# A convolution stage: one addition moves from GpSimd to VectorE, and one tile's variance from VectorE to ScalarE

**Profile.** The page is one execution under the profiler, slowest core; times in us unless marked ns, Lnnn a source line. Parts: engine busy times, 40 slices in busy tenths (PEclk is TensorE's granted clock), DMA queues, the critical chain, the costliest instruction groups (busy, mean ns, idle before and its releaser), DMA issues. The chain is left out here.

```text
span 5534.1 us, 75548 instructions
## 1 busy us (share of the span) xinstructions
PE 4918.6 (89%) x23936; PEld 3698.1 (67%) x23936; DVE 4475.2 (81%) x7803; ACT 3606.5 (65%) x7666; POOL 2436.8 (44%) x1540
## 2 busy tenths in 40 slices
PE   7999899999999996767777779898989989998987
PEld 6888788888888884555555545555555555555655
DVE  4333588888888885677767789999999999999998
ACT  3333577777777773333222258888888888788877
POOL 1000000000000002343344358888888888879897
PEclk9999999999999998888888889999999999999999
DMA  5665433333333332233222234444444444444443
GB/s 188 208 213 196 129 91 92 92 92 91 88 89 86 90 92 93 95 105 104 91 91 91 91 122 135 139 142 139 145 143 139 146 136 150 132 145 136 147 133 121
DMA packets 471612, 684.72 MB, mean 124 GB/s; under 512 B 99889, under 2 KB 230961, under 8 KB 471218
## 3 DMA queue, kind: packets, MB, share of 16 engines
q1 hardware_dynamic: 471218, 679.89, 39.5%
HBM read 478.43 MB, written 201.33 MB: 123 GB/s over the span
## 5 line engine op out<-in xcount | busy, mean ns | idle before, releaser
L1616 PE MATMUL p_bank<-p_g_h,p_win 128*128 128x512 f32 (+1 forms) x3328 | 1453.9, 437 | 152.3 <-POOL p_g_l L1344 77.7
L1616 PE MATMUL p_bank<-p_g_l,p_win 128*128 128x512 f32 (+1 forms) x3328 | 1347.3, 405 | 0.0
L1354 POOL TENSOR_TENSOR p_total<-p_total,p_bent 128x512 f32<-128x512 f32 x800 | 1127.8, 1420 | 246.5 <-ACT p_bent L1420 246.5
L1616 PEld LDWEIGHTS p_bank<-p_g_h,p_win 128*128 128x128 f32 (+1 forms) x3328 | 649.3, 195 | 520.8 <-issue 263.1
L605 DVE TENSOR_REDUCE p_nmax<-p_score 128x1 f32<-128x1024 f32 x512 | 627.2, 1225 | 165.8 <-PE p_score L484 165.7
L572 ACT ACTIVATE p_e_h<-p_turned 128x512 fp32r<-128x512 f32 x1024 | 556.7, 597 | 290.2 <-PE p_turned L496 290.0
L1344 POOL TENSOR_TENSOR p_g_l<-p_full,p_g_h 128x512 fp32r<-128x512 f32 (+1 forms) x416 | 688.1, 1654 | 102.0 <-ACT p_g_h L1387 87.6
L1616 PEld LDWEIGHTS p_bank<-p_g_l,p_win 128*128 128x128 f32 (+1 forms) x3328 | 653.7, 196 | 106.8
L855 POOL MEMSET p_ident<- 128x128 f32 x1 | 0.2, 205 | 1525.6 <-POOLq L362 1525.6
L612 DVE TENSOR_TENSOR p_e_l<-p_turned,p_e_h 128x512 fp32r<-128x512 f32 x1024 | 656.0, 682 | 11.1 <-ACT p_e_h L572 2.1
L562 ACT ACTIVATE p_expd<-p_score,p_nmax 128x1024 f32<-128x1024 f32 x512 | 574.3, 1122 | 11.0 <-DVE p_nmax L605 11.0
(11 more groups left out here) (196 smaller groups left out, 8501.8 us busy)
## 6 DMA issues: line engine op xcount, KB each, us to landing
p_win<-chosen SPq DMA_DIRECT2D x416, 256.0 KB, 2.8
p_win<-chosen SPq DMA_DIRECT2D x416, 192.0 KB, 3.1
p_f_win<-feat_rows SPq DMA_DIRECT2D x208, 256.0 KB, 3.7
p_f_win<-feat_rows SPq DMA_DIRECT2D x208, 192.0 KB, 4.1
p_x_tok<-in_x SPq DMA_DIRECT2D x16, 2048.0 KB, 10.8
qk_hi<-p_qk_out SPq DMA_DIRECT2D x64, 512.0 KB, 2.7
qk_lo<-p_qk_out SPq DMA_DIRECT2D x64, 512.0 KB, 3.6
v_split<-p_v_out SPq DMA_DIRECT2D x64, 512.0 KB, 3.2
```

What stands on the lines that cost most here:

```text
L1354: pool.tensor_tensor(row, row, bent[:, g, j - 1, :], ALU.add).then_inc(pool_added, 1)
L1616: ins = pe.matmul(bank[:, g, j, :], win[rows, v % 2, c, t * P:(t + 1) * P], gg[rows, v % 2, c, :], start=c == 0 and part == 0, stop=c == 1 ...
```

**Timings so far.**

| what | value |
|---|---|
| median of 3 runs | 5527.1 us (5525.05 to 5530.7) |
| the profiled execution | 5535.87 us, span 5534.1 us |
| busy in the whole span | PE 89%, DVE 81%, ACT 65%, POOL 44% |
| GpSimd, addition (L1354) | 800 times, 1420 ns each |
| ScalarE, square (L1391) | 832 times, 606 ns each |
| ScalarE, bend into bent (L1420) and into the bank | 688 ns and 673 ns each |
| VectorE, aggregate of one tile (L1507) | 166 ns each |

**Task.**

```python
top_feat = local_feat[jnp.arange(b)[:, None, None], jnp.arange(t)[None, None, :], top_A]
x = jnp.swapaxes(top_feat.reshape(b * n, t, c), 1, 2)
y = lax.conv_general_dilated(x, conv_w, window_strides=(1,), padding='VALID',
                             dimension_numbers=('NCH', 'OIH', 'NCH'), feature_group_count=c)
y = jnp.swapaxes(y + conv_b[None, :, None], 1, 2)
mu = jnp.mean(y, axis=-1, keepdims=True)
var = jnp.mean(jnp.square(y - mu), axis=-1, keepdims=True)
ln = (y - mu) * lax.rsqrt(var + LN_EPS) * ln_gamma + ln_beta
act = jnp.where(ln >= 0, ln, NEG_SLOPE * ln)
out = jnp.mean(act, axis=1)
```

**Modification.** Of the second quad, tile (1, 2) is now added by VectorE, from its bank, as first of three; ScalarE bends it in place in the bank instead of into the SBUF copy. The variance of that tile comes from a square on ScalarE, placed behind that of tile (1, 1), instead of from stats and variance on VectorE. The scratch tile of the squares becomes three rows. The counts that the semaphores wait for follow; the wait of an addition for the one of the same tile a step earlier is written in another way.

```diff
--- before.py
+++ after.py
@@ -1175,14 +1175,17 @@
     STEPS = B * TO
     BANKS = 4
     SPARE = 3
-    BY_DVE, BY_POOL = (0, 3), (1, 2)
-    SQUARED, COUNTED = (1, 3), (0, 2)
+
+
+    BY_DVE = ((0, 3), (2, 0, 3))
+    SQUARED, COUNTED = ((1, 3), (1, 2, 3)), ((0, 2), (0,))
 
     CONV_AT = {(0, 0): 1, (0, 1): 2, (0, 2): 3, (0, 3): 4, (1, 1): 5, (1, 2): 6, (1, 0): 7, (1, 3): 8}
     LIFT_AT = {(0, 0): 1, (0, 3): 2, (0, 2): 3, (0, 1): 4, (1, 2): 5, (1, 1): 6, (1, 3): 7, (1, 0): 8}
     BENT_AT = {(0, 0): 1, (0, 3): 2, (0, 1): 3, (0, 2): 4, (1, 2): 5, (1, 1): 6, (1, 0): 7, (1, 3): 8}
-    DVE_AT = {(0, 0): 1, (0, 3): 2, (1, 0): 3, (1, 3): 4}
-    POOL_AT = {(0, 1): 1, (0, 2): 2, (1, 2): 3, (1, 1): 4}
+    DVE_AT = {(0, 0): 1, (0, 3): 2, (1, 2): 3, (1, 0): 4, (1, 3): 5}
+    POOL_AT = {(0, 1): 1, (0, 2): 2, (1, 1): 3}
+    SQUARES, COUNTS = sum(map(len, SQUARED)), sum(map(len, COUNTED))
     with ExitStack() as ctx:
         def sb(name, shape, dt=F32):
             return ctx.enter_context(nc.sbuf_tensor("p4_" + name, shape, dt))
@@ -1222,7 +1225,7 @@
         full = sb("full", [P, 2, 2, C])
         g_h = sb("g_h", [P, 2, 2, C], F32R)
         g_l = sb("g_l", [P, 2, 2, C], F32R)
-        junk = sb("junk", [P, 2, C])
+        junk = sb("junk", [P, 3, C])
         bn = sb("bn", [P, 2, BANKS, 6])
         mv = sb("mv", [P, 2, BANKS, 2])
         eps = sb("eps", [P, 1])
@@ -1266,10 +1269,10 @@
         stored = sem("stored")
         block = ctx.enter_context(nc.Block())
 
-        def adds_until(v):
-
-
-            return 4 * (v - v // TO)
+        def adds_until(v, engine):
+
+
+            return len(engine) * (v - v // TO)
 
         @block.sync
         def _(sp):
@@ -1350,12 +1353,12 @@
                 row = total[:, v // TO % 2, g * BANKS + j, :]
                 pool.wait_ge(bent_done, NT * v + BENT_AT[g, j])
                 if v % TO > 1:
-                    pool.wait_ge(pool_added, adds_until(v - 1) - 4 + POOL_AT[g, j])
+                    pool.wait_ge(pool_added, adds_until(v - 2, POOL_AT) + POOL_AT[g, j])
                 pool.tensor_tensor(row, row, bent[:, g, j - 1, :], ALU.add).then_inc(pool_added, 1)
 
             def finish(b, t):
-                pool.wait_ge(dve_added, adds_until(b * TO + TO - 1))
-                pool.wait_ge(pool_added, adds_until(b * TO + TO - 1))
+                pool.wait_ge(dve_added, adds_until(b * TO + TO - 1, DVE_AT))
+                pool.wait_ge(pool_added, adds_until(b * TO + TO - 1, POOL_AT))
                 if NT * b + t > 1:
                     pool.wait_ge(finished, NT * b + t - 1)
                 pool.tensor_tensor(scaled[:, t % 2, :], total[:, b % 2, t, :], gain[:], ALU.mult).then_inc(gained, 1)
@@ -1371,7 +1374,6 @@
                 if v + 2 < STEPS:
                     low(v + 2, v % 2, 0)
                 add(v, 0, 2)
-                add(v, 1, 2)
                 if v + 2 < STEPS:
                     low(v + 2, v % 2, 1)
                 add(v, 1, 1)
@@ -1388,13 +1390,13 @@
 
             def square(v, g, j):
                 act.wait_ge(conv_done, NT * v + CONV_AT[g, j])
-                act.activation(junk[:, j // 2, :], bank[:, g, j, :], ACT.Square, scale=float(C) ** -0.5,
+                act.activation(junk[:, j - 1, :], bank[:, g, j, :], ACT.Square, scale=float(C) ** -0.5,
                                accum_out=mv[:, g, j, 1:2]).then_inc(squared, 1)
 
             def root(v, g):
 
-                act.wait_ge(squared, 4 * v + 2 * g + 2)
-                act.wait_ge(counted, 4 * v + 2 * g + 2)
+                act.wait_ge(squared, SQUARES * (v + g) if g else SQUARES * v + len(SQUARED[0]))
+                act.wait_ge(counted, COUNTS * (v + g) if g else COUNTS * v + len(COUNTED[0]))
                 three = parts[:, g, :].rearrange("p (j m) -> p j m", m=M)[:, :, 0:3]
                 act.activation(three, mv[:, g, :, 1:2].to_broadcast([P, BANKS, 3]), ACT.Sqrt, bias=eps[:]
                                ).then_inc(std_done, 1)
@@ -1411,12 +1413,12 @@
                     to = total[:, b % 2, g * BANKS + j, :]
                     if b >= 2:
                         act.wait_ge(gained, NT * (b - 1))
-                elif j in BY_DVE:
+                elif j in BY_DVE[g]:
                     to = bank[:, g, j, :]
                 else:
                     to = bent[:, g, j - 1, :]
-                    if adds_until(v - 1) > 0:
-                        act.wait_ge(pool_added, adds_until(v - 1) - 4 + POOL_AT[g, j])
+                    if adds_until(v - 1, POOL_AT) > 0:
+                        act.wait_ge(pool_added, adds_until(v - 1, POOL_AT) - len(POOL_AT) + POOL_AT[g, j])
                 act.activation(to, bank[:, g, j, :], ACT.Prelu, scale=rstd[:, g, j:j + 1], alpha=LEAK
                                ).then_inc(bent_done, 1)
 
@@ -1438,6 +1440,7 @@
                     high_part(v + 1, 1 - v % 2, 1)
                 std_high_part(v, 0)
                 square(v, 1, 1)
+                square(v, 1, 2)
                 bend(v, 0, 0)
                 bend(v, 0, 3)
                 square(v, 1, 3)
@@ -1503,7 +1506,7 @@
                 dve.bn_stats(bn[:, g, j, :], bank[:, g, j, :]).then_inc(bn_done, 1)
 
             def variance(v, g, j, n):
-                dve.wait_ge(bn_done, 4 * v + n)
+                dve.wait_ge(bn_done, COUNTS * v + n)
                 dve.bn_aggr(mv[:, g, j, :], bn[:, g, j, :]).then_inc(counted, 1)
 
             def inverse(v, g):
@@ -1522,7 +1525,7 @@
                 row = total[:, v // TO % 2, g * BANKS + j, :]
                 dve.wait_ge(bent_done, NT * v + BENT_AT[g, j])
                 if v % TO > 1:
-                    dve.wait_ge(dve_added, adds_until(v - 1) - 4 + DVE_AT[g, j])
+                    dve.wait_ge(dve_added, adds_until(v - 2, DVE_AT) + DVE_AT[g, j])
                 dve.tensor_tensor(row, row, bank[:, g, j, :], ALU.add).then_inc(dve_added, 1)
 
             for w in range(2):
@@ -1557,28 +1560,26 @@
                 variance(v, 0, 0, 1)
                 variance(v, 0, 2, 2)
                 if v > 0:
-                    add(v - 1, 1, 0)
-                    add(v - 1, 1, 3)
+                    for j in BY_DVE[1]:
+                        add(v - 1, 1, j)
                 if v + 2 < STEPS:
                     tap(v + 2, v % 2, 1)
                 inverse(v, 0)
                 levels(v, 0)
-                stats(v, 1, 2)
                 stats(v, 1, 0)
                 add(v, 0, 0)
-                variance(v, 1, 0, 4)
-                variance(v, 1, 2, 3)
+                variance(v, 1, 0, 3)
                 add(v, 0, 3)
                 if v + 2 < STEPS:
                     mean(v + 2)
                     fill(v + 2, v % 2, 0)
                 levels(v, 1)
             inverse(STEPS - 1, 1)
-            for j in BY_DVE:
+            for j in BY_DVE[1]:
                 add(STEPS - 1, 1, j)
-            dve.wait_ge(pool_added, 4 * (TO - 1) * B)
+            dve.wait_ge(pool_added, adds_until(STEPS - 1, POOL_AT))
             for t in range(NT):
-                dve.wait_ge(dve_added, 4 * (TO - 1) * B)
+                dve.wait_ge(dve_added, adds_until(STEPS - 1, DVE_AT))
                 dve.tensor_tensor(total[:, 1, t, :], total[:, 1, t, :], gain[:], ALU.mult).then_inc(gained, 1)
                 dve.wait_ge(gained, NT * (B - 1) + t + 1)
                 dve.wait_ge(mid_loaded, 16 * B)
@@ -1600,8 +1601,8 @@
 
             def wait_for_bank(v, g, j):
 
-                if v >= 0 and j in BY_DVE and v % TO > 0:
-                    pe.wait_ge(dve_added, adds_until(v) - 4 + DVE_AT[g, j])
+                if v >= 0 and j in BY_DVE[g] and v % TO > 0:
+                    pe.wait_ge(dve_added, adds_until(v - 1, DVE_AT) + DVE_AT[g, j])
                 elif v >= 0:
                     pe.wait_ge(bent_done, NT * v + BENT_AT[g, j])
```

**Forecast.** The prediction took a ring of waits through VectorE, TensorE and ScalarE, with VectorE almost gapless, to bound the convolution; 0.65 + 0.29 = 0.94 us in each of 200 steps, 188 us, gave 5715 us, range 5610 to 5825.

**After the run.** The kernel now needs 2.5% more time.

The changed kernel takes 5668.5 us (median of 4 runs, 5667.3 to 5670.5), beside 5528.9 us for the kernel before on the same chips: a ratio of 1.0252, with a 95% interval of 1.0234 to 1.0269. It is 140 us slower.

What follows compares the result with a forecast made beforehand.

Steps and rivals of the forecast that it cites:

- 0.65 us for the addition: VectorE's new addition stands ahead of the one TensorE's turn waits for, so the turn comes about 0.65 us later each step.
- 0.29 us for ScalarE's square: Square of 0.60 us plus 0.20 us accumulator reading, against 0.51 us idle ahead of ScalarE's first bend: bend 0.29 us later.
- VectorE's total work fell by 0.18 us a step: On VectorE, a statistic (0.685 us) and an aggregate (0.166 us) are exchanged for an addition (0.673 us): 0.18 us less.
- strongest way to the other side: Neighbouring steps absorb the shift, VectorE's total work decides, 0.18 us times 208 saved: 5490 us; chance of faster 0.08.
- such a slower tap: VectorE's 96-row tap, wholly beside GpSimd's other subtraction, slows 0.7 us, replacing ScalarE's 0.29: 1.35 us a step, about 5797 us.
- 200 steps at the same price: Over the convolution, 0.94 us more in each of 200 steps, 188 us in all.
- the ring of waits: VectorE's second-quad additions, TensorE's turn, lift, ScalarE's first bend, VectorE's addition, next convolution, second turn, back to VectorE; GpSimd not on it.

**Why the prediction was right in direction and what its sum missed.**

The forecast was slower, 5715 us; measured were 5668.5 us, inside its range of 5610 to 5825 us. Its sum was 0.94 us more in each of 200 steps: 0.65 us for the addition and 0.29 us for ScalarE's square.

**The main cause: one addition more where the rest of the step waits for VectorE.** With the addition alone moved to VectorE the kernel took 5671.2 us against 5668.5 us with the whole change, a step of 11.45 against 11.44 us. With only the variance moved to a square on ScalarE it took 5532.7 us, a ratio of 0.9995 to the kernel before. The whole loss comes with the addition. The forecast named its place: it stands ahead of the last addition, for which TensorE's turn waits. The traces bear that out: the turn starts 0.15 us after the last addition has ended, before and after, while in the changed kernel the convolution ahead of it would have let it go 0.25 us earlier. Behind the same addition, on VectorE itself, stands the 96-row tap, and in the whole change the longest chain goes from the additions through that tap and not through the turn; this the forecast held only for possible. That VectorE's total work fell by 0.18 us a step saved nothing: the statistic that left had filled time in which VectorE otherwise waits for ScalarE's bend (0.43 us in the kernel with the variance alone moved), and with the addition moved but the statistic left on VectorE, the time was the same. The forecast's strongest way to the other side, that neighbouring steps absorb the shift so that only VectorE's total work counts, 5490 us, didn't come about; the regular steps repeat to 0.02 us.

**The size of the addition: 0.65 us forecast, 0.60 measured.** With GpSimd's subtraction made to wait until the tap was done, so that nothing held the tap, the step was 11.01 us, 0.60 us above the 10.41 of before.

**The square: 0.29 us forecast, nothing measured.** The forecast added the square's 0.60 us and the 0.20 us of reading its accumulator, and set them against 0.51 us of idle time. In the timeline the second square starts 0.57 us after the first, as the record of the reading overlaps both, and the bend came 1.71 us after the turn, where it came 1.70 us after it before. The step that failed is this term: durations were added where the distance from start to start was wanted.

**The tap: put down as what could come on top, and it was the second term.** The 96-row tap went from 0.99 to 1.46 us, since GpSimd, relieved of an addition, starts its subtraction 0.45 us ahead of the tap. When the subtraction was made to wait for the tap, the tap took 0.68 us, the step fell from 11.44 to 11.01 us and the kernel to 5596.3 us. Of the 1.04 us that a regular step lost, 0.60 are the addition and 0.43 the held tap. The forecast named such a slower tap, at 0.7 us, only as what could happen if the tap ran beside the subtraction, and left it out of its sum. Taking the tap's 0.99 us for its own time was wrong too: it was held already, with slack. The Trainium skill says in "SBUF — State Buffer", section "Who interferes with whom", that a VectorE instruction with two SBUF inputs contends with a GpSimd instruction that reads SBUF. It calls that contention an exclusive lock and says that issue order decides who blocks. The traces agree: the tap reads two SBUF tensors and takes 0.68 us with no GpSimd instruction beside it, and 1.01, 1.45 or 1.78 us when it meets one, ending 0.55 to 0.62 us after that one, while the addition, with one input in PSUM, takes 0.67 us in every kernel.

**The count: 200 steps at the same price was wrong, and this is why the sum came out too high.** The forecast said that GpSimd isn't on the ring of waits that sets the step. In five steps of each image from the second on, where GpSimd also finishes the tiles of the image before, it is: it was busy 65.36 of 68.06 us in the first such stretch, and TensorE waited up to 5.0 us at a time for its subtraction, with the granted clock at 0.87 on average. Taking an addition of 1.42 us a step from it shortened those five steps to 64.00 us, at a clock of 1.00. With the finishing work cut down to 16 columns, the same change cost 205 us (5417.4 to 5622.7 us), near the 208 us of 200 times 1.04; with it, 140 us. The price of a step was forecast 0.10 us too low (20 us in all), and the 65 us given back were missed.

**Luck.** That the sum came within 47 us owes something to errors that offset each other. The 0.29 us for the square, which cost nothing, stood where the tap's 0.43 us were missing, and the 20 us that were missing in the price of the steps stood against the 65 us that were given back.

**The clock.** The granted clock fell to 1.2 GHz in 23 stretches of the convolution before, 143 us in all, all but one in the five-step stretches in which GpSimd also finishes tiles and TensorE stood waiting for it; in the kernel after it fell in one stretch of 3 us. The Trainium skill, "TensorE: Matmul & The Clock Gate", Part 1, has the clock follow how busy the array has lately been; the traces fit that, as in the kernels in which that wait is gone at most one such stretch is left, the longest of them 7 us.

**What stays open.** How much of the 65 us is the shorter GpSimd queue and how much the clock wasn't separated; the two went away together.

**What to carry to other kernels.**

Before moving work to the engine with the most of it, look for where its stream waits: work taken from a place where the engine would otherwise wait saves nothing, and work put in ahead of an instruction that others need can cost nearly its whole length in each step, here 0.60 us for an addition of 0.67 us. Relieving an engine that is off the path also moves its next instruction forward; look at what that will run beside. And price a change for each kind of step on its own: the few steps in which another engine sets the time can give back a third of the loss.

**What the runs showed of the hardware that was not expected.**

- A tap of 512 columns takes 0.68 us alone and up to 1.78 us beside GpSimd, and ends 0.55 to 0.62 us after the GpSimd instruction that had begun ahead of it. GpSimd's instructions are held in the same way: its addition took 1.28 us, or 1.79 us when it began while a tap was running (at 4610.56 us in the timeline after).
- On ScalarE a square with accumulation has two records, 0.60 us and 0.20 us, but a second square behind it started 0.57 us after it.
